# A graph and attention kernel: another order of loads and first batches, and identity transpositions at the start

### What is the reference?

```python
h = relu(layernorm(x))
x = x + (adj @ h) @ W0 + b0
h = relu(layernorm(x))
q, k, v = h @ Wq + bq, h @ Wk + bk, h @ Wv + bv      # 8 heads of 32
scores = q @ k.T / sqrt(32) + (1 - adj) * -1e9       # for each head
x = x + softmax(scores) @ v @ Wo + bo
```

### Which lines change?

The x of batch 1 is loaded third, that of batch 2 fifth; the replicated b0 comes behind both, and Wk ahead of Wq. The first normalisation of batch 0 is written, split and signalled in its two chunks. Up to 35 transpositions of the identity, whose result is not used, are put around the transposition of adj and behind the first aggregation. The lists of the five engines in `fill` get another order. `steps` and `drain` stay as they are.

```diff
+        first_f, first_hi, first_lo = sem("first_f"), sem("first_hi"), sem("first_lo")
...
             load_x(Batch(0))
             load(adj_nat[:, :, :], rows(adj), adj_in)
+            load_x(Batch(1))
             load(w_in[:, 0, :, :], feat(w0), w0_in)
+            load_x(Batch(2))
             load(b0_bc[:, :], b0.partition_broadcast(P), b0_in)
-            load_x(Batch(1))
+            load(w_in[:, 2, :, :], feat(wk), wk_in)
             load(w_in[:, 1, :, :], feat(wq), wq_in)
-            load(w_in[:, 2, :, :], feat(wk), wk_in)
-            load_x(Batch(2))
...
# GpSimd
                 power(b, 0, h0_f)
                 scaled(b, 0)
-                pool.wait_ge(b0_in, 16)
-                add_b0(b)
-                w0_low_part()
                 shifted(c, 0)
                 power(c, 0, h0_f)
                 scaled(c, 0)
-                wk_low_part(0)
+                w0_low_part()
+                pool.wait_ge(b0_in, 16)
+                add_b0(b)
                 shifted(d, 0)
                 power(d, 0, h0_f)
                 scaled(d, 0)
                 add_b0(c)
-                wk_low_part(1)
+                wk_low_part(0)
                 power(b, 1, h1_ready)
                 scaled(b, 1)
+                wq_low_part()
                 pool.wait_ge(c_ready, 1)
                 add_c(b)
-                wq_low_part()
-                shifted(e, 0)
+                wk_low_part(1)
                 wv_low_part()
...
# VectorE
+            def high_first(c):
+
+                dve.wait_ge((first_f, h0_f)[c], 1)
+                nc.vector.tensor_copy(h0_s[:, HI, c, :], h0[:, c, :]).then_inc((first_hi, h0_hi)[c], 1)
+
+            def low_first(c):
+
+                dve.wait_ge((first_hi, h0_hi)[c], 1)
+                nc.vector.tensor_tensor(h0_s[:, LO, c, :], h0[:, c, :], h0_s[:, HI, c, :].bitcast(f32),
+                                        ALU.subtract).then_inc((first_lo, h0_lo)[c], 1)
...
                 gather(b, 0)
                 shifted(b, 0)
                 stats_x(c)
-                high_part(b, h0_s, h0, h0_f, yt_mm, h0_hi)
+                gather(c, 0)
                 adj_low_part()
-                low_part(b, h0_s, h0, h0_hi, h0_lo)
-                gather(c, 0)
+                high_first(0)
+                high_first(1)
+                low_first(0)
+                low_first(1)
                 stats_x(d)
                 gather(d, 0)
-                setup_far()
                 low_from_psum(b, yt_s, d_ps[0], yt_hi, yt_lo)
-                bias_row()
...
# ScalarE
+            def norm_first(c):
+
+                act.wait_ge(nb_done[0], 1)
+                nc.scalar.activation(h0[:, c, :], xt[:, 0, c, :], ACT.Relu, bias=nb[0][:, c:c + 1],
+                                     scale=rs[0][:, c:c + 1]).then_inc((first_f, h0_f)[c], 1)
...
-                norm_x(b)
                 adj_high_part()
+                norm_first(0)
+                norm_first(1)
                 w0_high_part()
-                scale_wq()
-                wk_high_part()
                 high_from_psum(b, yt_s, d_ps[0], yt_mm, out0_mm, yt_hi)
                 norm_x(c)
+                wk_high_part()
+                norm_x(d)
+                scale_wq()
...
# TensorE
+                warm(10)
                 transpose_adj()
+                warm(10)
+                pe.wait_ge(nb_done[0], 1)
+                warm(10)
                 wait(pe, adjt_ready, 1)
                 aggregate(b, d_ps[0])
-                bias_product()
+                warm(5)
                 wait(pe, w0_ready, 1)
                 graph_product(b, d_ps[1])
                 aggregate(c, s_ps[0])
+                bias_product()
                 graph_product(c, s_ps[1])
                 transpose_h1(b, pt_ps[0])
                 aggregate(d, s_ps[2])
+                wait(pe, wq_ready, 1)
+                project_qk(b, 0, wq_s, d_ps[0])
                 wait(pe, wk_ready, K)
                 project_qk(b, 1, wk_s, d_ps[1])
-                wait(pe, wq_ready, 1)
-                project_qk(b, 0, wq_s, d_ps[0])
...
```

More of the change, by code:

```diff
@@ L420, in fill @@
                 scaled(c, 1)
+                add_c(c)
+                shifted(e, 0)
+                add_b0(d)
                 power(e, 0, h0_f)
-                add_c(c)
-                add_b0(d)
                 scaled(e, 0)
-                add_b0(e)
+                wo_low_part()
                 shifted(d, 1)
@@ L428, in fill @@
                 scaled(d, 1)
-                add_c(d)
+                add_b0(e)
                 shifted(f, 0)
                 power(f, 0, h0_f)
-                scaled(f, 0)
                 low_part(d, h1t_s, h1t, h1t_hi, v_mm, h1t_lo)
                 low_part(e, yt_s, yt, yt_hi, out0_mm, yt_lo)
+                add_c(d)
+                scaled(f, 0)
                 add_b0(f)
@@ L441, in fill @@
                 qk_low_part(d, 1)
-                wo_low_part()
             def step(b, n):
@@ L720, in fill @@
                 high_part(d, h0_s, h0, h0_f, yt_mm, h0_hi)
+                setup_biases()
                 low_part(d, h0_s, h0, h0_hi, h0_lo)
+                bias_row()
                 stats_x(e)
-                gather(e, 0)
+                low_from_psum(b, h1t_s, pt_ps[0], h1t_hi, h1t_lo)
                 graph_residual(c, s_ps[1])
-                low_from_psum(b, h1t_s, pt_ps[0], h1t_hi, h1t_lo)
                 stats_x1(c)
                 gather(c, 1)
-                setup_biases()
+                gather(e, 0)
                 low_from_psum(d, yt_s, s_ps[2], yt_hi, yt_lo)
+                setup_far()
+                qk_low_from_psum(b, 0, bqs, d_ps[0])
+                qk_low_from_psum(b, 1, bk_col, d_ps[1])
                 scale_far()
-                qk_low_from_psum(b, 1, bk_col, d_ps[1])
-                qk_low_from_psum(b, 0, bqs, d_ps[0])
                 low_from_psum(c, h1t_s, pt_ps[0], h1t_hi, h1t_lo)
@@ L736, in fill @@
                 gather(d, 1)
-                high_part(e, h0_s, h0, h0_f, yt_mm, h0_hi)
-                stats_x(f)
-                low_part(e, h0_s, h0, h0_hi, h0_lo)
                 dve.wait_ge(far_ready, 1)
                 find_min(b, 0, 0)
+                find_min(b, 0, 1)
+                stats_x(f)
+                gather(f, 0)
                 qk_low_from_psum(c, 1, bk_col, d_ps[0])
-                find_min(b, 0, 1)
+                high_part(e, h0_s, h0, h0_f, yt_mm, h0_hi)
+                low_part(e, h0_s, h0, h0_hi, h0_lo)
+                find_min(b, 0, 2)
                 high_part(d, h1t_s, h1t, h1t_f, v_mm, h1t_hi, H1T_FROM_PSUM)
-                gather(f, 0)
-                find_min(b, 0, 2)
                 qk_low_from_psum(c, 0, bqs, o_ps)
                 find_min(b, 0, 3)
+                high_part(e, yt_s, yt, yt_f, out0_mm, yt_hi, YT_FROM_PSUM)
                 find_min(b, 0, 4)
-                high_part(e, yt_s, yt, yt_f, out0_mm, yt_hi, YT_FROM_PSUM)
                 find_min(b, 0, 5)
@@ L754, in fill @@
                 qk_high_part(d, 0)
+                find_min(b, 0, 7)
                 graph_residual(e)
+                high_part(f, h0_s, h0, h0_f, yt_mm, h0_hi)
                 stats_x1(e)
                 gather(e, 1)
-                high_part(f, h0_s, h0, h0_f, yt_mm, h0_hi)
-                find_min(b, 0, 7)
                 find_min(c, 1, 0)
                 move_probs(b, 6)
-                qk_high_part(d, 1)
+                invert_sums(b)
                 find_min(c, 1, 1)
                 move_probs(b, 7)
-                invert_sums(b)
+                qk_high_part(d, 1)
             def step(b, n):
@@ L992, in fill @@
                 b, c, d, e, f = (Batch(u) for u in range(5))
-                norm_x(b)
                 adj_high_part()
+                norm_first(0)
+                norm_first(1)
                 w0_high_part()
-                scale_wq()
-                wk_high_part()
                 high_from_psum(b, yt_s, d_ps[0], yt_mm, out0_mm, yt_hi)
                 norm_x(c)
+                wk_high_part()
+                norm_x(d)
+                scale_wq()
+                high_from_psum(c, yt_s, s_ps[0], yt_mm, out0_mm, yt_hi)
                 wv_high_part()
-                norm_x(d)
-                high_from_psum(c, yt_s, s_ps[0], yt_mm, out0_mm, yt_hi)
                 wq_high_part()
@@ L1005, in fill @@
                 high_from_psum(b, h1t_s, pt_ps[0], h1t_mm, v_mm, h1t_hi)
+                high_from_psum(d, yt_s, s_ps[2], yt_mm, out0_mm, yt_hi)
                 wo_high_part()
-                high_from_psum(d, yt_s, s_ps[2], yt_mm, out0_mm, yt_hi)
+                act.wait_ge(bqs_ready, 1)
+                qk_high_from_psum(b, 0, bqs, d_ps[0])
                 qk_high_from_psum(b, 1, bk_col, d_ps[1])
                 norm_x1(c)
-                act.wait_ge(bqs_ready, 1)
-                qk_high_from_psum(b, 0, bqs, d_ps[0])
                 high_from_psum(c, h1t_s, pt_ps[0], h1t_mm, v_mm, h1t_hi)
+                move_v(b, pt_ps[1])
```

(31 more changed lines are left out.)

### What does the profiler show before the change?

One profiled execution on the slowest core, in us unless ns is written; L12 is line 12 of the kernel. 1 busy time (PEld: TensorE's weight loads), 2 busy tenths in 40 slices (PEclk: granted clock), 3 DMA queues, 4 the chain that ended last, 5 costly groups with the idle time before them and its releaser, 6 DMA issues.

```text
span 559.8 us, 17295 instructions
## 1 busy us (share of the span) xinstructions
PE 541.3 (97%) x5049; PEld 501.9 (90%) x5049; DVE 489.3 (87%) x1979; ACT 489.1 (87%) x1546; POOL 397.9 (71%) x510
## 2 busy tenths in 40 slices
PE   2899999999999999999999999999999999999997
PEld 2789899999999999999999999999999999999985
DVE  4777988898889898888898888999888989888997
ACT  3589988998988898989898899899898889898994
POOL 4767777878777877777877877787877787775410
PEclk9999999999999999999999999999999999999999
DMA  7068676666776676677667677676677667667781
GB/s 225 2 139 196 156 178 144 144 160 154 170 178 153 148 162 150 158 173 167 158 143 164 151 183 154 154 170 149 150 174 166 155 152 164 151 140 173 167 191 41
DMA packets 53117, 86.87 MB, mean 155 GB/s; under 512 B 10272, under 2 KB 12064, under 8 KB 53024
## 3 DMA queue, kind: packets, MB, share of 16 engines
q1 hardware_dynamic: 53024, 85.76, 66.7%
HBM read 10.23 MB, written 8.39 MB: 33 GB/s over the span
## 4 chain that ended last, share of the span: by engine, by line
PE 90%; POOL 3%; issue 2%; DVE 2%; DMA 1%; ACT 1%; SPq 1%; POOLq 0%; DVEq 0%
PE d_ps L1148 45%; PE pt_ps L1214 19%; PE s_ps L1202 12%; PE o_ps L1233 10%; PE d_ps L1174 2%; DMA xt<-in_x_dram 1%; PE d_ps L1221 1%; POOL rs L331 1%; POOL h1t_s L318 0%; POOL qk_s L318 0%; DMA qk_st<-qk_s 0%; DVE st L552 0%; SPq L251 0%; PE pt_ps L1140 0%; ACT h L935 0%
## 5 line engine op out<-in xcount | busy, mean ns | idle before, releaser
L978 ACT ACTIVATE probs<-s_ps,nmax 128x256 f32<-128x256 f32 x512 | 238.3, 485 | 7.0 <-DVE nmax L598 3.3
L598 DVE CUSTOM_DVE_ANT_0 s_ps<-s_ps,far 128x256 f32<-128x256 f32 x512 | 205.8, 449 | 34.9 <-PE s_ps L1202 32.4
L1214 PE MATMUL pt_ps<-ident,probs 128*128 128x128 f32 x1024 | 148.6, 273 | 0.3
L988 ACT ACTIVATE probs_t<-pt_ps 128x512 f32<-128x512 f32 x160 | 98.7, 618 | 25.7 <-PE pt_ps L1214 24.9
L1214 PEld LDWEIGHTS pt_ps<-ident,probs 128*128 128x128 f32 x1024 | 117.0, 140 | 2.6 <-ACT probs L978 1.6
L1202 PE MATMUL s_ps<-qk_st 128*128 128x256 f32 x512 | 114.1, 306 | 1.2 <-ACT probs L978 0.9
L978 ACT ACTIVATION_READ_ACCUMULATOR probs<-s_ps,nmax 128x1 f32 x512 | 111.1, 217 | 0.0
L1202 PEld LDWEIGHTS s_ps<-qk_st 128*128 128x128 f32 x512 | 78.1, 191 | 13.8 <-issue 11.6
L318 POOL TENSOR_TENSOR attn_s<-attn,attn_s 128x512 fp32r<-128x512 f32 x31 | 43.5, 1402 | 64.7 <-DVE attn_s L534 64.7
L318 POOL TENSOR_TENSOR qk_s<-qk_f,qk_s 128x512 fp32r<-128x512 f32 x60 | 77.6, 1294 | 13.8 <-DVE qk_s L546 13.8
L598 DVE DVE_READ_ACCUMULATOR2_ANT nmax<- 128x1 f32 x512 | 72.1, 141 | 0.0
(11 more groups left out here) (121 smaller groups left out, 996.7 us busy)
## 6 DMA issues: line engine op xcount, KB each, us to landing
qk_st<-qk_s SPq DMA_DIRECT2D x512, 128.0 KB, 2.5
xt<-in_x_dram SPq DMA_DIRECT2D x32, 256.0 KB, 3.2
out_dram<-x SPq DMA_DIRECT2D x31, 256.0 KB, 2.8
adj_nat<-in_adj_dram SPq DMA_DIRECT2D x1, 256.0 KB, 3.0
w_in<-in_L_gnn_weight_dram SPq DMA_DIRECT2D x1, 256.0 KB, 3.6
w_in<-in_L_gnn_Wq_dram SPq DMA_DIRECT2D x1, 256.0 KB, 5.7
w_in<-in_L_gnn_Wk_dram SPq DMA_DIRECT2D x1, 256.0 KB, 5.9
w_in<-in_L_gnn_Wv_dram SPq DMA_DIRECT2D x1, 256.0 KB, 6.3
```

Of the source, the lines that this page charges most:

```text
L598: last = nc.vector.tensor_tensor_reduce(bank[:, c, :], bank[:, c, :], far[:, c, :], 1.0, BIG, ALU.add, ALU.min, nmax[:, b.slot(2), h, c:c ...
L978: last = nc.scalar.activation(probs[:, h % 4, c, :], s_ps[h % S_BANKS][:, c, :], ACT.Exp, bias=nmax[:, b.slot(2), h, c:c + 1], scale=-1.0, ...
L988: nc.scalar.activation(probs_t[:, b.slot(2), h, :, :], pt_ps[h % 2][:, :, :], ACT.Copy).then_inc(pt_out[h % 2], 1)
L1214: last = nc.tensor.transpose(pt_ps[h % 2][:, d, P * c:P * (c + 1)], probs[:, h % 4, c, P * d:P * (d + 1)], ident[:, :])
```

### How long did it take before?

| what | value |
|---|---|
| time, median of 3 runs | 562.61 us (562.58 to 563.2) |
| the profiled execution: its own time, its span | 561.63 us, 559.8 us |
| TensorE (PE) busy | 541.3 us, 97% |
| VectorE (DVE) busy | 489.3 us, 87% |
| ScalarE (ACT) busy | 489.1 us, 87% |
| GpSimd (POOL) busy | 397.9 us, 71% |
| TensorE's share of the chain that ended last | 90% |

### Did it help?

The kernel now needs 0.97% less time.

| | before | after |
|---|---|---|
| time, median | 562.61 us (562.58 to 563.2, 4 runs) | 557.49 us (557.44 to 557.68, 4 runs) |
| the profiled execution: its own time, its span | 561.63 us, 559.8 us | 557.44 us, 555.6 us |
| TensorE busy | 541.3 us | 545.5 us |

The ratio of after to before is 0.9903 (95% interval 0.9883 to 0.9923): 5.1 us faster. The two spans differ by only 4.2 us, because the profiled execution of before lay 1 us under the median of its kernel.

A forecast was written before the change was run, and what follows sets the result against it. The prediction took a chain of waits to bound the kernel's start: 3.2, 1.3 and about 1 us gained make 5.5 us, less 0.7 us for GpSimd leaves 4.8 us, so 557.8 us, between 556.0 and 560.0.

The forecast's parts named there:

- What bounds the start: Start of the kernel: nothing is saturated; a chain through batch 1's x, VectorE's statistics and batch 0's split sets the time.
- The aggregation starts near 8.3 us: First aggregation, at the start: begins near 8.3 us instead of 11.52, 3.2 us gained.
- had left 1.1 us: Start, behind h0 of batch 0 finished at 7.14 us: about 1.1 us left for the rest of the split.
- The first product gets 1.3 us shorter: First aggregation's product on TensorE: identity transpositions ahead of it bring it to its later length, 1.3 us gained.
- The graph product gains about 1 us: Graph product behind the first aggregation: about 1 us gained, the same way and by no longer following the bias product.
- 5.5 us at the first residual: First residual: the gains of the start together make 5.5 us there.
- The gain moves on to the end: From 25 us on: TensorE nearly always busy with the same work, so an earlier start moves everything behind it.
- 0.7 us off for a late GpSimd: GpSimd, 4.45 of 5 us busy, gets its weight parts later in its order: 0.7 us taken off the gain.
- The way to a slower kernel: Start: twenty transpositions outlast h0's split, GpSimd or VectorE late for projections; some 2 us added, 564.5 us; slower: chance 0.05.

### Why was the prediction right?

The kernel got 5.1 us faster, 4.8 us were forecast. The main cause are two parts of the change that both shorten its start. The x of batch 1 is loaded earlier and lands at 6.48 us in place of 8.04, so the first aggregation starts 2.07 us earlier. And identity transpositions keep TensorE occupied until that product, so that its clock is at the higher level from 7.81 us on in place of 17.70, and the first two products take 3.34 us together in place of 5.35. The medians of the kernels that have the new order of the lists show that both parts count:

| | x of batch 1 loaded late | loaded third |
|---|---|---|
| no identity transpositions | 562.54 us (no halves either) | 559.80 us |
| with identity transpositions | 560.91 us | 557.49 us; timed again, 556.62 us |

The kernel before took 562.1 to 562.6 us. With all but the order of the lists undone the gain is gone (ratio 1.0002, 0.9987 to 1.0018). With the old loads put back alone, 3.4 to 4.3 us of it are lost; with the identity transpositions taken out alone, 2.3 to 3.2 us. The new loads alone, in the old lists, gained 1.5 us. Against the 562.54 us, the earlier x alone brings 2.7 us, the transpositions alone 1.6, and both together 5.1 to 5.9; that they bring more together than one by one is within the spread of the runs (2.6 us and more in the three kernels that lack a part). Splitting the first normalisation by halves brought nothing: with it written and split as a whole the kernel took 556.34 us. It may even cost something. In the profiles of all four kernels with the halves about 1 us is lost near 409 us, where a cast on VectorE begins just behind a subtraction on GpSimd and takes 1.5 us; in the four without the halves the cast takes about 0.4 us. How the halves at the start could lead to that was not isolated.

Point by point:

- *What bounds the start is the chain from the landing of the x of batch 1 over VectorE's statistics to the split of batch 0.* Right. In the five profiles with the new lists in which this x landed between 5.48 and 9.65 us, the first aggregation started 2.95 to 2.97 us behind the landing. In the old lists it was 3.48 us, and 2.79 with the new loads.
- *The aggregation starts near 8.3 us, 3.2 us earlier.* This was the term that was mis-sized: it started at 9.45 us, 2.07 us earlier. The prediction let the statistics fit in before h0, the first normalisation of batch 0, is done. But the x landed at 6.48 us, the statistics ended at 7.66, and h0 was done at 7.02. In a second profile of the same kernel the x landed at 5.07, and the aggregation did start at 8.36, 1.14 us behind h0, where the prediction had left 1.1 us. So the sum was sound, but its condition held in only one of four profiles with the new lists and loads; in the others the x landed at 5.48 to 6.48 us.
- *The first product gets 1.3 us shorter since TensorE is occupied ahead of it.* Right: 2.90 to 1.67 us. With the transpositions taken out it was 2.90 again, though the split and the loads stayed, and the first clock record of the higher level began at 17.59 us.
- *The graph product gains about 1 us, by the same means and by no longer standing behind the bias product.* 0.8 us, from its own length (2.45 to 1.67). The bias product had cost it nothing: from the end of the aggregation to the start of the graph product it took 1.51 us before and 1.49 after. Only with the new loads in the old lists, where the aggregation ended earlier, did it stand in the way: there it waited 0.84 us for its bias.
- *5.5 us at the first residual.* 4.1 us in the profile (18.42 to 14.33 us), short mostly by the term of the first aggregation.
- *The gain moves on to the end, since TensorE is nearly always busy from 25 us on.* Right in the main: 4.1 us at 50 us, 5.0 from 67 to about 285 us, 3.9 after the loss near 409 us, and 4.2 at the end.
- *0.7 us off for a late GpSimd.* This did not come. On the contrary 0.9 us were gained between 50 and 67 us. There VectorE waits for an x that SyncE issues behind the transfers of q and k. Where this wait was 0.50 to 0.65 us (all four profiles with identity transpositions), TensorE had no idle time there; where it was 1.31 to 1.51 us (the old lists), TensorE was idle for 0.5 to 0.7 us, and where it was 2.19 to 2.28 us (the new lists without identity transpositions), for 1.2 to 1.3 us. Why the wait comes out so differently was not isolated by a run.
- *The way to a slower kernel: the twenty transpositions end only after the split.* They ended at 8.79 us and the split at 9.32; in the second profile they ended at 8.44 by the profile's modelled ends, and the aggregation began at 8.36, without idle time between. There the profile's chain of waits runs over the transpositions and no longer over the split, which ended at 8.22 us. So they cost nothing to speak of, but there is no room left.

So the mechanism of the start was right, but that the sum of 4.8 us came so close to the measured 5.1 us is partly luck. The start gained 1.4 us less than forecast (4.1 in place of 5.5). The stretch from 50 to 67 us gained 0.9 us, where 0.7 was taken off for a late GpSimd. Most of that was lost again near 409 us, so that the two profiles differ by 4.2 us. The medians differ by 5.1 us because the profiled execution of before lay 1 us under its median.

What stays open: the new loads and the identity transpositions were not run together in the old lists, so what the new order adds to the two is known only by differences (559.80 us with loads, halves and order against 560.58 with the loads alone, whose intervals overlap).

### What carries over to other kernels?

Where an engine works a list off in order, a step that waits for a transfer and that nobody needs yet holds everything behind it: look for the landing at the head of the chain, and load first what stands first in that list. At the start of a kernel, work that keeps TensorE occupied until its first real product can pay, and most if it ends just ahead of that product: with the old loads 4.11 us of idle time lay between, the clock fell during the product, and the first two products took 1.95 and 2.18 us in place of 1.67 each. Follow a gain from stage to stage down to the end: here 5.0 us at 67 us were 3.9 at 451 us.

### What did the runs show of the hardware?

**Landing times differ between executions.** With the same load order the x of batch 1 landed at 6.48 us and at 5.07 us in two profiles of the changed kernel (557.44 and 556.19 us). Over all eight profiles it landed at 5.07 to 6.48 us when loaded third and at 8.04 to 9.65 us when loaded fifth, so the order shows clear of this spread.

**A cast on VectorE can take 3.4 times as long beside GpSimd.** In the kernel before, the first high part (0.43 us elsewhere) began just behind a subtraction on GpSimd:

```profile
8.62 1.27 POOL L318 TENSOR_TENSOR w_s<-w_in,w_s 128x512 fp32r<-128x512 f32 x1
8.71 1.47 DVE L534 CAST h_s<-h 128x512 fp32r<-128x512 f32 x1
```

It ended 0.3 us behind that subtraction. With the new loads alone no work of GpSimd ran beside this cast and it took 0.43 us, which is part of the 2.45 us by which the aggregation moved there. In the changed kernel the same happens once later: a cast of a projection that began at 409.32 us, 0.05 us behind GpSimd's subtraction, took 1.52 us. With the first normalisation split as a whole this cast began 0.17 us ahead of the subtraction and took 0.42 us. The Trainium skill, "SBUF — State Buffer", section "Who interferes with whom", says that a cast in one of VectorE's two-port modes and an instruction of GpSimd share a port pair, which the first to start holds to its end. The rows agree: both slow casts began behind the subtraction and ended 0.3 us behind it.
